# From level 64 on, a two-layer spiral scan's filler matmuls are set to 1750 streamed columns per level on average

## The chip, the cores and the metric

The kernel runs on the 8 cores of one Trainium2 chip. Each core takes 8 of the 64 images and the cores exchange nothing. The metric is the device time of the slowest core in microseconds (us), the median of several runs. The engines are named as in the profile: PE is the matrix engine (TensorE), PEld its weight loads, DVE VectorE, ACT ScalarE, POOL GpSimd, SP SyncE.

## The reference

Four layers follow each other on a tensor of 64 images of 32x32 cells with 128 channels. Layers 0 and 3 are scans along a spiral from the centre outwards, layers 1 and 2 are attentions over the 1024 cells of an image. A scan step is:

```
local = g[:, ci, :]
neigh = (nb * nm[None, :, None]).sum(axis=1) / nc
u = jnp.concatenate([local, neigh], axis=-1)
y_sc = jnp.tanh(u @ w1 + b1) @ w2 + b2
g = g.at[:, ci, :].set(local + y_sc[:, None] * w_y[None, :])
```

`ci` is the cell, `nb` its up to four neighbours; the hidden width is 256, held as two halves of 128. A cell needs the new values of those neighbours that come before it on the spiral.

## The kernel before, in words

The channels lie on the 128 partitions. The host groups the 1024 cells into 123 levels: all cells of a level depend only on cells of earlier levels, so a level is done at once for its cells and all 8 images. A level has 17 cells at first, 8 at levels 56 to 63, 7 at levels 64 to 71, and then fewer and fewer down to 1 at levels 120 to 122. The program runs scan 0, the two attention layers as one pipeline, and scan 1.

Since the update adds a multiple of one fixed vector to a cell, the kernel need not multiply the new state again. For each batch (a pair of levels) PE computes the products of the old state and of the neighbour sums ahead of time (`products`, L1268; `own_products` and `near_products`), DVE scales them into `ready` (L934), and per level only a short loop is left, from engine to engine:

- DVE adds the last scalar steps of the neighbours to `ready` and gets `pre` (L918, L920), for the first half of the hidden width and then for the second.
- ACT takes the tanh of each half into `hidden` (L1155).
- PE multiplies both halves with the broadcast w2 (`steps`, L1301) and tells `y_done`; the next level's L920 and L918 wait for that.
- Beside the loop DVE updates `state` (L971), and POOL adds neighbour sums for later levels (`near`, L744, L751 and L624).

A fp32 matmul shows as two records in the trace, so `steps` of one level is `x4`. The outermost cells form a tail whose products are taken at once: at level 86 `tail_products` of the old state, at level 89 those of the neighbour sums (both L1290, 248 columns). In scan 0 alone DVE also prepares the attention's weights, the last part (`join_heads`, L909 to L914) at level 90.

PE's queue is written by hand in `scan(n)`. After the steps and the products of a level come `idle_products` (L1308): matmuls of a zero bf16 tile, 512 columns each, whose result nobody reads. How many is set by `fill(lv)`: it counts the columns that the level streams anyway (4 passes for fp32), takes them from a wanted number (3600 up to level 31, 2600 up to 55, 2000 from 56 on) and rounds the rest up to whole matmuls of 512. PE works in order, so a level's `steps` starts only when the idle matmuls issued before it have streamed. At the end of scan 0 PE waits for the last `updated` and goes on with the attention's first projections (L1405).

Of the kernel before, what the change touches and what calls it, by code (L numbers as in the profile page):

```python
# [16 lines left out]
SIDE = 32  # L17
# [4 lines left out]
BANK = 512  # L22
CORES = 8
IMAGES = BATCH // CORES
# [45 lines left out]
LEVELS = max(LEVEL.values()) + 1  # L70
MEMBERS = [sorted((c for c in LEVEL if LEVEL[c] == lv), key=RING.get) for lv in range(LEVELS)]
WIDE = IMAGES * max(len(m) for m in MEMBERS)

BATCHED = [[c for c in m if c not in TAIL] for m in MEMBERS]
# [308 lines left out]

WARM_IMAGES = 5
WARM = [20, 14]
FILL_EARLY, FILL_MIDDLE, FILL_LATE = 3600, 2600, 2000

TAIL_OWN, TAIL_NEAR, TAKE_TAIL = TAIL_BATCH - 2, TAIL_BATCH + 1, TAIL_BATCH + 2

# [9 lines left out]
def late_count(n, batch):  # L399

    per = [len(sums) + len(edges) for sums, edges in LATE_SUMS]
    return n * sum(per) + sum(per[:batch + 1])
# [17 lines left out]
def starts(lv):  # L420

    return lv < len(BATCH_OF) and BATCHES[BATCH_OF[lv]].start == lv


def fill(lv):

    columns = (2 * len(MEMBERS[lv]) + 4 * len(BATCHED[lv])) * 4 * IMAGES
    wanted = FILL_EARLY if lv < SIDE else FILL_MIDDLE if lv < 56 else FILL_LATE
    return max(0, -(-(wanted - columns) // BANK))


def is_job(i):
# [37 lines left out]
def network(nc, ctx, t):  # L470
# [774 lines left out]
    def _(pe):  # L1245

        def weigh_reach(n):

            pe.wait_ge(scan_weights_ready, (n + 1) * (2 + HALVES))
            for h in range(HALVES):  # L1250
                mm = nc.tensor.matmul(reach_ps[:, h:h + 1], w1_sum[n][:, tile(h)], wy_col[n][:], start=(h == 0), stop=True,
                                      skip_group_check=True)
            mm.then_inc(reach_raw, 1)
# [18 lines left out]
        def own_products(n, batch):  # L1272

            positive(pe, ready_done, HALVES * (n * len(BATCHES) + batch - 2))
            products(n, batch, w1_own[n], state[n % 2])

        def near_products(n, batch):

            pe.wait_ge(late_summed, late_count(n, batch))
            if BATCHES[batch].start in CHUNK_STARTS[1:]:  # L1280

                pe.wait_ge(chunk_summed, chunk_count(n, CHUNK_STARTS.index(BATCHES[batch].start)))
                pe.wait_ge(outer_summed, (n + 1) * len(OUTER_SUMS))
            products(n, batch, w1_sum[n], near).then_inc(products_done, 1)

        def tail_products(n, weights, source):

            first, wide = PLACE[TAIL[0]], IMAGES * len(TAIL)
            for h in range(HALVES):
                mm = nc.tensor.matmul(tail_ps[:, h * wide:(h + 1) * wide].rearrange("p (n b) -> p n b", b=IMAGES),  # L1290
                                      weights[:, tile(h)], by_cell(source, first, 1, len(TAIL)),
                                      start=source is not near and h == 0, stop=source is near, skip_group_check=True)
            return mm

        def steps(n, lv):

            positive(pe, updated, n * LEVELS + lv - 2)
            wide = IMAGES * len(MEMBERS[lv])
            for h in range(HALVES):
                pe.wait_ge(tanh_done, HALVES * (done(n, lv) - 1) + h + 1)  # L1300
                mm = nc.tensor.matmul(y_ps(lv)[:, 0:wide], w2_wide[n][h][:], hidden[lv % 2][h][:, 0:wide],  # L1301
                                      start=(h == 0), stop=(h == HALVES - 1))
            mm.then_inc(y_done, 1)

        def idle_products(count):

            for m in range(count):
                nc.tensor.matmul(idle_ps, idle[:, 0:P], idle[:], start=True, stop=True)  # L1308

        def scan(n):  # L1310

            pe.wait_ge(copied, n * IMAGES + WARM_IMAGES)
            idle_products(WARM[n])
            pe.wait_ge(copied, (n + 1) * IMAGES)
            for batch in range(3):
                own_products(n, batch)

            for engine in SHARES:
                pe.wait_ge(first_summed[engine], (n + 1) * len(GROUPS) * len(FIRST_SUMS[engine]))
            for batch in range(2):  # L1320
                near_products(n, batch)
            for lv in range(LEVELS):
                steps(n, lv)
                if starts(lv + 2):
                    near_products(n, BATCH_OF[lv + 2])
                if starts(lv + 3):
                    own_products(n, BATCH_OF[lv + 3])
                if lv == TAIL_OWN:
                    tail_products(n, w1_own[n], state[n % 2])
                if lv == TAIL_NEAR:  # L1330

                    pe.wait_ge(late_summed, late_count(n, BATCH_OF[TAIL_BATCH]))
                    tail_products(n, w1_sum[n], near).then_inc(tail_done, 1)
                idle_products(fill(lv))
                if n == 0 and lv == 45:
                    weigh_reach(1)

# [131 lines left out]
        pe.wait_ge(ones_filled, 2)  # L1469
        weigh_reach(0)  # L1470
        scan(0)
        pe.wait_ge(heads_ready, HEADS_READY)

# [5 lines left out]

        pe.wait_ge(out_ready, 2 * JOBS)  # L1480
        scan(1)


# [27 lines left out]
```

## Time and profile before

| | |
|---|---|
| time, median of 3 runs | 969.9 us (969.62 to 970.7) |
| profiled execution, its own time | 969.57 us |
| its span (slowest core, core 3) | 968.0 us |
| spans of the 8 cores | 963.5 to 968.0 us |
| mean granted TensorE clock of the cores | 0.989 to 0.995 |
| scan 0, levels 64 to 122 (core 3) | 193.7 to about 292 us |
| scan 1, levels 64 to 122 (core 3) | 867.0 us to the end |
| busy share of the span | PE 94%, DVE 65%, ACT 49%, POOL 47% |
| share of the chain that ended last | PE 76%, POOL 8%, issue 7%, DVE 5% |
| idle matmuls (L1308) | 710, 204.4 us busy, 14% of the chain |

Times in the trace are us from the span's start, on core 3 where nothing else is said. A granted clock of 1.00 is the full 2.4 GHz, 0.50 is 1.2 GHz. The time lies 1.6 us above the span of the same execution. A period below is the time from one level's first tanh to the next level's.

### The profile page before, as it was taken

The numbers are of one execution on the slowest core, as the hardware profiler recorded it, in microseconds if no ns is written. First come the engines' busy times: TensorE is split into PE (matmuls) and PEld (weight loads), VectorE is DVE, ScalarE is ACT, GpSimd is POOL, SyncE is SP. The second block draws the span as 40 slices with busy tenths as digits, with TensorE's granted clock in tenths as the row PEclk, the third lists the DMA queues.
The fourth block names the chain that finished last, engine by engine and source line by source line (L and its number), as shares of the span: only waits on it lengthen the run. The fifth ranks groups of instructions, "written<-read, shape, count | busy, mean of one in ns | idle before, by whom it ended". The sixth has DMA issues, their size and how long they took to land.

```text
span 968.0 us, 20725 instructions; the slowest of 8 cores (963.5 to 968.0 us)
## 1 busy us (share of the span) xinstructions
PE 913.4 (94%) x4662; PEld 609.5 (63%) x4662; DVE 632.2 (65%) x2282; ACT 471.0 (49%) x1081; POOL 451.0 (47%) x1244
## 2 busy tenths in 40 slices
PE   0799999999999899999999999999989999999998
PEld 0588788777764355555555555544468878877775
DVE  0777766666547577777777777776377766655463
ACT  0422222333334577878888888887422222233332
POOL 0746564553100255555555555556664655455210
PEclk9899999999999899999999999999989999999999
DMA  8000000000000000000000000000000000001112
GB/s 201 5 2 1 1 2 2 1 2 2 1 2 22 13 14 13 13 13 13 13 13 13 13 13 13 13 13 2 2 1 2 1 1 3 1 12 38 31 45 55
DMA packets 19413, 15.07 MB, mean 16 GB/s; under 512 B 7904, under 2 KB 16096, under 8 KB 19296
## 3 DMA queue, kind: packets, MB, share of 16 engines
q1 hardware_dynamic: 17056, 13.22, 5.5%
q10 hardware_dynamic: 2240, 0.53, 0.3%
q8 instruction: 44, 0.72, 0.3%
q14 instruction: 73, 0.60, 0.2%
HBM read 5.22 MB, written 4.33 MB: 10 GB/s over the span
## 4 chain that ended last, share of the span: by engine, by line
PE 76%; POOL 8%; issue 7%; DVE 5%; DMA 2%; ACT 2%; ACTq 0%; POOLq 0%; DVEq 0%
PE psum L1268 24%; PE psum L1308 14%; PE psum L1301 10%; PE psum L1382 10%; PE psum L1350 4%; PE psum L1405 3%; POOL probs_low L777 2%; PE psum L1364 2%; PE psum L1390 2%; PE psum L1419 2%; PE psum L1388 2%; PE psum L1387 2%; DMA b2wy<-L_conv_b 2%; DVE near L624 1%; POOL near L624 1%
## 5 line engine op out<-in xcount | busy, mean ns | idle before, releaser
L1155 ACT ACTIVATE hidden<-pre,reach 128x40 f32<-128x40 f32 (+14 forms) x488 | 144.6, 342 | 344.1 <-DVE pre L918 256.0
L777 POOL TENSOR_TENSOR probs_low<-probs,probs_high 128x512 fp32r<-128x512 f32 x128 | 164.0, 1281 | 160.3 <-DVE probs_high L1034 157.2
L744 POOL TENSOR_TENSOR near<-near,state 128x8 f32<-128x8 f32 (+4 forms) x528 | 120.7, 250 | 236.6 <-DVE state L971 230.6
L1308 PE MATMUL psum<-idle 128*128 128x512 bf16 x710 | 204.4, 391 | 6.9 <-ACT state L1108 5.7
L1007 DVE TENSOR_REDUCE top<-psum 128x1 f32<-128x1024 f32 x128 | 156.6, 1225 | 65.9 <-PE psum L1364 63.7
L1301 PEld LDWEIGHTS psum<-hidden,w_wide 128*128 128x128 f32 x984 | 142.6, 191 | 57.3 <-issue 36.9
L1183 ACT ACTIVATE psum<-psum,top 128x1024 f32<-128x1024 f32 x128 | 139.4, 1089 | 40.4 <-DVE top L1007 40.3
L1177 ACT ACTIVATE probs<-psum 128x512 f32<-128x512 f32 x256 | 138.5, 595 | 40.5 <-PE psum L1350 39.8
L1268 PE MATMUL psum<-near,w_sum 128*128 128x32 f32 (+8 forms) x728 | 149.1, 353 | 3.8 <-POOL near L751 1.8
L1301 PE MATMUL psum<-hidden,w_wide 128*128 128x40 f32 (+15 forms) x984 | 144.2, 268 | 4.3 <-ACT hidden L1155 3.8
L1268 PE MATMUL psum<-state,w_own 128*128 128x32 f32 (+8 forms) x728 | 145.0, 347 | 0.0
L1382 PE MATMUL psum<-probs,v 128*128 128x512 f32 x256 | 137.7, 620 | 2.1 <-DVE state L1054 1.8
L1268 PEld LDWEIGHTS psum<-near,w_sum 128*128 128x128 f32 x728 | 112.4, 205 | 10.9 <-issue 6.7
L1308 PEld LDWEIGHTS psum<-idle 128*128 128x128 bf16 x710 | 76.0, 114 | 58.7 <-issue 17.5
L1268 PEld LDWEIGHTS psum<-state,w_own 128*128 128x128 f32 x728 | 109.6, 198 | 3.7
L934 DVE TENSOR_SCALAR ready<-psum,reach_inverse,b_inverse 128x240 f32<-128x240 f32 (+14 forms) x236 | 86.4, 408 | 32.6 <-PE psum L1268 30.8
L918 DVE TENSOR_TENSOR pre<-psum,ready 128x32 f32<-128x32 f32 (+14 forms) x476 | 84.8, 211 | 26.6 <-PE psum L1301 25.3
L1387 PE MATMUL psum<-probs_high,v_high 128*128 128x512 f32 x128 | 101.6, 793 | 0.0
L971 DVE SCALAR_TENSOR_TENSOR state<-psum,wy_col,state 128x16 f32<-128x16 f32 (+8 forms) x400 | 99.6, 285 | 2.5 <-PE psum L1301 2.1
L920 DVE SCALAR_TENSOR_TENSOR pre<-psum,ready 128x16 f32<-128x16 f32 (+1 forms) x182 | 31.2, 173 | 76.3 <-PE psum L1301 70.2
L1034 DVE CAST probs_high<-probs 128x512 fp32r<-128x512 f32 x128 | 54.3, 424 | 35.2 <-ACT probs L1177 33.4
L624 POOL TENSOR_TENSOR near<-state,near 128x16 f32<-128x16 f32 (+29 forms) x226 | 71.4, 347 | 2.0
(106 smaller groups left out, 900.6 us busy)
## 6 DMA issues: line engine op xcount, KB each, us to landing
state<-x_cells SPq DMA_DIRECT2D x8, 512.0 KB, 11.2
kq<-kq SPq DMA_DIRECT2D x32, 128.0 KB, 2.3
y_cells<-state SPq DMA_DIRECT2D x7, 512.0 KB, 3.2
kq<-shift_row SPq DMA_DIRECT2D x64, 4.0 KB
y_cells<-state SPq DMA_DIRECT2D x2, 256.0 KB, 2.6
w_own<-L_conv_w ACTq DMA_DIRECT2D x2, 128.0 KB, 10.9
w_sum<-L_conv_w ACTq DMA_DIRECT2D x2, 128.0 KB, 11.8
shift_row<-turned SPq DMA_DIRECT2D x16, 8.0 KB, 1.4
```

What stands on the lines that cost most here:

```text
L744: nc.gpsimd.tensor_tensor(target, target, by_cell(state[1 - n % 2], term, step, k), ALU.add).then_inc(late_summed, 1)
L777: nc.gpsimd.tensor_tensor(probs_low[n % 2][:], probs[u % PROBS], probs_high[n % 2][:], ALU.subtract).then_inc(probs_split, 1)
L971: ins = nc.vector.scalar_tensor_tensor(cells, rings(y_ps(lv), column, k), wy_col[n][:], cells, ALU.mult, ALU.add)
L1007: nc.vector.reduce_max(top[i % 2][:, m:m + 1], rows_ps[m % 2][:], AX_X, negate=True).then_inc(row_max, 1)
L1155: nc.scalar.activation(hidden[lv % 2][h][:, 0:wide], source[:, h, 0:wide], ACT.Tanh, scale=reach[n][:, h:h + 1]).then_inc(tanh_done, 1)
L1177: nc.scalar.activation(probs[u % PROBS], keys_ps[u % 2], ACT.Exp).then_inc(probs_ready, 1)
L1183: nc.scalar.activation(rows_ps[m % 2][:], rows_ps[m % 2][:], ACT.Exp, bias=top[i % 2][:, m:m + 1], accum_out=total[i % 2][:, m:m + 1]).the ...
L1268: mm = nc.tensor.matmul(out, weights[:, tile(h)], cells, start=source is not near and h + column == 0, stop=source is near, skip_group_che ...
L1301: mm = nc.tensor.matmul(y_ps(lv)[:, 0:wide], w2_wide[n][h][:], hidden[lv % 2][h][:, 0:wide], start=(h == 0), stop=(h == HALVES - 1))
L1308: nc.tensor.matmul(idle_ps, idle[:, 0:P], idle[:], start=True, stop=True)
L1382: nc.tensor.matmul(mix_ps, v[i % 2][:, t], probs[u % PROBS], start=(m == 0), stop=False).then_inc(mixed, 1)
L1387: nc.tensor.matmul(mix_ps, v_high[i % 2][:, t], probs_high[n % 2][:], start=False, stop=False)
```

## The change

Up to level 63 nothing changes. From level 64 on the wanted number is 1750 instead of 2000, and the rest is not rounded up for each level: the difference to 1750 is added to an account, as many whole matmuls of 512 as the account holds are issued, and what remains goes on to the next level. The counts are worked out once for all levels (`FILLS`). The same counts hold for both scans.

```
-FILL_EARLY, FILL_MIDDLE, FILL_LATE = 3600, 2600, 2000
+FILL_EARLY, FILL_MIDDLE, FILL_LATE, FILL_LAST = 3600, 2600, 2000, 1750
...
-def fill(lv):
-
-    columns = (2 * len(MEMBERS[lv]) + 4 * len(BATCHED[lv])) * 4 * IMAGES
-    wanted = FILL_EARLY if lv < SIDE else FILL_MIDDLE if lv < 56 else FILL_LATE
-    return max(0, -(-(wanted - columns) // BANK))
+def fills():
+
+    counts, owed = [], 0
+    for lv in range(LEVELS):
+        columns = (2 * len(MEMBERS[lv]) + 4 * len(BATCHED[lv])) * 4 * IMAGES
+        if lv < 64:
+            wanted = FILL_EARLY if lv < SIDE else FILL_MIDDLE if lv < 56 else FILL_LATE
+            counts.append(max(0, -(-(wanted - columns) // BANK)))
+        else:
+            owed += FILL_LAST - columns
+            counts.append(max(0, owed // BANK))
+            owed -= BANK * counts[-1]
+    return counts
...
-                idle_products(fill(lv))
+                idle_products(FILLS[lv])
```

The counts that the two functions give, for levels 64 to 122 (columns: what the level streams without filler, by the code's own count):

| levels | columns | idle matmuls before | idle matmuls now |
|---|---|---|---|
| 64 to 71 | 1344 | 2 each | 0 1 1 1 0 1 1 1 |
| 72 to 79 | 1152 | 2 each | 1 1 1 2 1 1 1 1 |
| 80 to 87 | 960 | 3 each | 2 1 2 1 2 1 2 2 |
| 88 to 95 | 768, 832 | 3 each | 1 2 2 2 2 2 2 1 |
| 96 to 103 | 640 | 3 each | 3 2 2 2 2 2 3 2 |
| 104 to 111 | 448 | 4 each | 2 3 2 3 2 3 3 2 |
| 112 to 119 | 256 | 4 each | 3 3 3 3 3 3 2 3 |
| 120 to 122 | 64 | 4 each | 4 3 3 |

That is 232 idle matmuls in a scan's levels instead of 299: 67 fewer in each scan. Nothing else moves on any engine. The lines of the changed file stand 11 further down (L1301 is L1312, L1268 is L1279, L1290 is L1301, L1308 is L1319).

PE's queue before, scan 0, from the steps of level 64 on (hidden: the tanh of a level, idle: the filler):

```order
L1301 MATMUL psum<-hidden_0,w_wide_0 128x56
L1301 MATMUL psum<-hidden_1,w_wide_1 128x56
L1268 MATMUL psum<-near,w_sum 128x112 x2
L1308 MATMUL psum<-idle 128x512 x2
L1301 MATMUL psum<-hidden_0,w_wide_0 128x56
L1301 MATMUL psum<-hidden_1,w_wide_1 128x56
L1268 MATMUL psum<-state,w_own 128x112 x2
L1308 MATMUL psum<-idle 128x512 x2
```

The same place in the changed kernel:

```order
L1312 MATMUL psum<-hidden_0,w_wide_0 128x56
L1312 MATMUL psum<-hidden_1,w_wide_1 128x56
L1279 MATMUL psum<-near,w_sum 128x112 x2
L1312 MATMUL psum<-hidden_0,w_wide_0 128x56
L1312 MATMUL psum<-hidden_1,w_wide_1 128x56
L1279 MATMUL psum<-state,w_own 128x112 x2
L1319 MATMUL psum<-idle 128x512
```

Level 65's steps follow directly on the products of level 64; level 65 itself is left with one idle matmul.

PE's queue before, scan 0, levels 86 (its steps, products and the tail's products) and 87:

```order
L1301 MATMUL psum<-hidden_0,w_wide_0 128x40
L1301 MATMUL psum<-hidden_1,w_wide_1 128x40
L1268 MATMUL psum<-near,w_sum 128x64 x2
L1290 MATMUL psum<-state,w_own 128x248 x2
L1308 MATMUL psum<-idle 128x512 x3
L1301 MATMUL psum<-hidden_0,w_wide_0 128x40
```

And in the changed kernel:

```order
L1312 MATMUL psum<-hidden_0,w_wide_0 128x40
L1312 MATMUL psum<-hidden_1,w_wide_1 128x40
L1279 MATMUL psum<-near,w_sum 128x64 x2
L1301 MATMUL psum<-state,w_own 128x248 x2
L1319 MATMUL psum<-idle 128x512 x2
L1312 MATMUL psum<-hidden_0,w_wide_0 128x40
```

One of the three idle matmuls between the tail's products and the steps of level 87 is gone.

## Rows read from the trace of the kernel before

**Rows 1.** Cores: span of a core, mean granted TensorE clock.

```profile
core 1: 963.5 us, clock 0.995
core 3: 968.0 us, clock 0.989
```

**Rows 2.** Page, costliest groups: the idle matmuls (count; busy us, mean ns; idle before).

```profile
L1308 PE MATMUL psum<-idle 128*128 128x512 bf16 x710 | 204.4, 391 | 6.9 <-ACT state L1108 5.7
```

**Rows 3.** Timeline of PE, levels 103 to 105 (start us, duration us, instruction, count).

```profile
261.63 0.82 PE L1308 MATMUL psum<-idle 128*128 128x512 bf16 x3
...
263.16 1.04 PE L1308 MATMUL psum<-idle 128*128 128x512 bf16 x4
264.04 0.52 PE L1301 MATMUL psum<-hidden,w_wide 128*128 128x24 f32 x4
```

**Rows 4.** Timeline of ACT, first tanh of levels 80, 81, 86, 104, 105, 112, 117, 118, 119.

```profile
219.58 0.55 ACT L1155 ACTIVATE hidden<-pre,reach 128x40 f32<-128x40 f32 x2 [1.01 <-DVE pre L918]
221.13 0.55 ACT L1155 ACTIVATE hidden<-pre,reach 128x40 f32<-128x40 f32 x2 [1.01 <-DVE pre L918]
...
229.43 0.55 ACT L1155 ACTIVATE hidden<-pre,reach 128x40 f32<-128x40 f32 x2 [1.10 <-DVE pre L918]
...
261.82 0.52 ACT L1155 ACTIVATE hidden<-pre,reach 128x24 f32<-128x24 f32 x2 [1.00 <-DVE pre L918]
263.34 0.52 ACT L1155 ACTIVATE hidden<-pre,reach 128x24 f32<-128x24 f32 x2 [1.00 <-DVE pre L918]
...
275.09 0.51 ACT L1155 ACTIVATE hidden<-pre,reach 128x16 f32<-128x16 f32 x2 [1.14 <-DVE pre L918]
...
283.43 0.51 ACT L1155 ACTIVATE hidden<-pre,reach 128x16 f32<-128x16 f32 x2 [1.17 <-DVE pre L918]
285.40 0.51 ACT L1155 ACTIVATE hidden<-pre,reach 128x16 f32<-128x16 f32 x2 [1.47 <-DVE pre L918]
286.89 0.51 ACT L1155 ACTIVATE hidden<-pre,reach 128x16 f32<-128x16 f32 x2 [0.99 <-DVE pre L918]
```

**Rows 5.** Timeline, scan 0: PE around the tail at level 86, DVE at level 91.

```profile
230.96 1.87 PE L1290 MATMUL psum<-state,w_own 128*128 128x248 f32 x4
232.66 0.83 PE L1308 MATMUL psum<-idle 128*128 128x512 bf16 x3
233.32 0.53 PE L1301 MATMUL psum<-hidden,w_wide 128*128 128x40 f32 x4
...
240.95 0.14 DVE L914 COPY kq_bias<-bk_rows 64x1 f32<-64x1 f32 x1
241.13 0.29 DVE L918 TENSOR_TENSOR pre<-psum,ready 128x32 f32<-128x32 f32 x2
```

**Rows 6.** Timeline of PE and DVE, end of scan 0.

```profile
292.00 1.02 PE L1308 MATMUL psum<-idle 128*128 128x512 bf16 x4
292.26 0.23 DVE L971 SCALAR_TENSOR_TENSOR state<-psum,wy_col,state 128x8 f32<-128x8 f32 x1 [1.07 <-PE psum L1301]
292.86 1.45 PE L1405 MATMUL psum<-state,kq_rows 128*128 128x512 f32 x3
```

**Rows 7.** Timeline of DVE and PE, level 69 and the start of 70.

```profile
202.45 0.70 DVE L934 TENSOR_SCALAR ready<-psum,reach_inverse,b_inverse 128x112 f32<-128x112 f32 x2 [0.20 <-PE psum L1268]
202.61 0.55 PE L1301 MATMUL psum<-hidden,w_wide 128*128 128x56 f32 x4
203.32 0.17 DVE L920 SCALAR_TENSOR_TENSOR pre<-psum,ready 128x16 f32<-128x16 f32 x1 [0.17 <-PE psum L1301]
```

**Rows 8.** Windows: us, PE, PEld, DVE, ACT, POOL busy (instructions), granted clock, DMA.

```profile
179.20:193.70 14.50, 14.11 (x76) 10.71 (x74) 8.40 (x45) 4.69 (x16) 8.00 (x33) 1.00 0.01 2
715.30:720.10 4.80, 3.37 (x13) 2.66 (x13) 4.70 (x21) 1.44 (x5) 3.85 (x13) 0.64 0.02 3
720.10:726.40 6.30, 5.80 (x26) 5.17 (x27) 4.53 (x23) 1.86 (x6) 2.10 (x9) 0.73 0.00 1
```

**Rows 9.** Timeline of ACT, tanh of levels 2 and 3, scan 0 and scan 1.

```profile
49.94 0.69 ACT L1155 ACTIVATE hidden<-pre,reach 128x128 f32<-128x128 f32 x2 [2.30 <-DVE pre L918]
52.27 0.69 ACT L1155 ACTIVATE hidden<-pre,reach 128x128 f32<-128x128 f32 x2 [1.63 <-DVE pre L918]
...
722.74 0.70 ACT L1155 ACTIVATE hidden<-pre,reach 128x128 f32<-128x128 f32 x2 [1.99 <-DVE pre L918]
725.88 0.40 ACT L1155 ACTIVATE hidden<-pre,reach 128x128 f32<-128x128 f32 x1 [2.45 <-DVE pre L918]
```

More of the change, by code:

```diff
@@ L422, in starts @@
     return lv < len(BATCH_OF) and BATCHES[BATCH_OF[lv]].start == lv
-def fill(lv):
-    columns = (2 * len(MEMBERS[lv]) + 4 * len(BATCHED[lv])) * 4 * IMAGES
-    wanted = FILL_EARLY if lv < SIDE else FILL_MIDDLE if lv < 56 else FILL_LATE
-    return max(0, -(-(wanted - columns) // BANK))
+def fills():
[10 more added lines that the diff above has]
+    return counts
+FILLS = fills()
 def is_job(i):
```

## The prediction

> **What bounds the kernel now.** I read the cores first: all eight run the same program, and their spans lie 4.5 us apart [rows 1], the longer with the lower mean clock. The time is 969.57 us for this execution, the span 968.0, so 1.6 us lie outside; the median of the runs, 969.9, is 0.3 above it, and I take my sum off the median.
>
> The page then shows 710 idle matmuls with 204.4 us busy [rows 2]. A busy PE says nothing of whether they cost anything: they cost where a level's `steps` stands ready and an idle matmul still streams. That is read from the timeline. Three of them stand in 0.82 us, four in 1.04, so one more takes about 0.22 [rows 3]. With four, issued from 263.16 on, `steps` of level 105 starts at 264.04, though the tanh of level 105 began at 263.34 and both halves took 0.52, to 263.86 [rows 3, 4]. The first half's products could have begun before the second half's tanh ended. Level 104 came behind three idle matmuls: its period, 261.82 to 263.34, is 1.52 us; the seven periods from 263.34 to 275.09, behind four, take 11.75, or 1.68 each [rows 4]. So there are two limits per level: a floor, the loop of DVE, ACT and PE, and above it PE's own queue. Where the queue is longer than the floor, an idle matmul taken away is worth up to 0.22; elsewhere nothing.
>
> **The change, term by term.** It removes 67 idle matmuls per scan; 67 x 0.22 would be 14.7 us per scan if all stood on the path. By stretch:
>
> - Levels 105 to 111, seven periods of 1.68 against the floor of 1.52 [rows 4]: 7 x 0.16 = 1.1 us. One or two idle matmuls go ahead of each; one (0.22) already covers the 0.16.
> - Levels 112 to 117: the five periods from 275.09 to 283.43 take 8.34, or 1.67; the floor is the 1.49 of level 118 (285.40 to 286.89), which has no products of its own ahead of it [rows 4]. 6 x 0.18 = 1.1 us. (The sixth, 1.97, holds a delay of 0.3 on DVE that nothing here touches.)
> - Levels 81 to 85: five periods in 8.30, 1.66 each, against 1.55 of level 80 [rows 4]: 5 x 0.11 = 0.5 us.
> - Level 87: the tail's products, three idle matmuls and then the steps follow without a gap [rows 5], far behind the tanh of level 87, which began at about 231. One idle matmul goes: 0.2 us. Level 90 is built the same in scan 1: 0.2. In scan 0 it gives nothing, since DVE copies weights until 241.09 and takes the sums for level 91 directly behind, at 241.13 [rows 5]; an earlier PE only waits for it.
> - End of scan 0: the last update is over at 292.49, but the four idle matmuls keep the first projection until 292.86 [rows 6]. With three, 0.2 us.
> - Levels 65, 67, 69: the steps end at 203.16, but DVE's `ready`, which the same sum needs, at 203.15 [rows 7]. Earlier steps find the second releaser 0.01 later. I take 0.1 us for the three and level 71, at most 0.4.
> - Levels 72 to 79, 88 to 104 and 118 to 122: they stand on their floors, as level 104 does; some 30 idle matmuls go there for nothing, as PE idles instead. Level 91 in scan 1 may give 0.1.
>
> Scan 0: 1.1 + 1.1 + 0.5 + 0.2 + 0.2 + 0.1 = 3.2. Scan 1, taken by the same rows: 1.1 + 1.1 + 0.5 + 0.2 + 0.2 + 0.1 + 0.1 = 3.3. Together 6.5 us. The bounds of this term: 5.5 if half of the short stretches turn on another wait (POOL's sums, DVE's `ready`), 7.2 if levels 65 to 71 give all.
>
> The price of one idle matmul is where I chose. The page gives a mean of 391 ns [rows 2], but that is from issue to the modelled end, and such matmuls overlap; by the timeline the next one starts 0.22 later. The Trainium skill (TensorE: Matmul & The Clock Gate, section "Back-to-back issue gap") has N/2.4 + 2.5 ns for matmuls in a row at full clock, 216 ns here. By the 391 the three places where a whole idle matmul counts in full (levels 87 and 90, the end of scan 0, four in all) would give 0.7 us more; by the page's figure nothing changes. I take the timeline's.
>
> **What the removed work did.** The idle matmuls keep PE streaming, and the granted clock hangs on that in this trace. Levels 56 to 63 stream 8 x 2048 columns in 14.5 us, 1130 per us, and the clock stays at 1.00 [rows 8]. Around level 0 of scan 1, 3776 columns in 4.8 us, 790 per us, PE is busy for 3.37 of 4.80; the clock is at 0.64 there and 0.73 in the 6.3 us behind it [rows 8], so it fell to 1.2 GHz in both. After the change the levels from 64 on stream 1750 in 1.5 to 1.6 us, about 1120 per us on average, like levels 56 to 63. But the account is uneven: levels 64 and 65 stream 3200 in 3.2 us (1000 per us), level 64 alone 1344 in 1.6 (840), and levels 118 and 119 3072 in 2.9 (1060, with 1280 in 1.5 for the first). These lie between the two stretches, and nothing in the trace decides them. The eight cores go through them at different times, and the slowest sets the time.
>
> What a fall costs: the period of level 2 is 2.33 us in scan 0 and 3.14 in scan 1, where the clock was low [rows 9], so 0.8 us for such a stretch in dense levels. At level 65 half the clock streams 1856 columns in 1.55 us, still under the period of 1.6, so only the steps and their wait stretch: I estimate 0.5. At the attention's start it would be more, at most the spread of the cores, 4.5 [rows 1]. I take about two falls more on the slowest core over the whole run, 1.2 us; bounds 0 and eight falls of 0.8, 6.4.
>
> The sum: 969.9 - 6.5 + 1.2 = 964.6 us. A gain of 0.5%; about 0.2% (2 us) is what a measurement of this kernel can tell from no change.
>
> **The rivals.**
>
> - *The clock holds everywhere.* Then the whole 6.5 is gained: 963.4. For it: the mean rate is that of levels 56 to 63, which held. Against it: the holes at levels 64 and 118. Chance 0.25, beside 0.5 for my forecast (one to four falls on the slowest core, 963.8 to 966.6).
> - *Another wait takes the place of PE's queue.* If the floor of levels 105 to 117 isn't reached because `ready` or POOL's sums come late, half of the 4.4 us there goes: 966.8. Against it: level 104 and levels 118 and 119 reach their floors with the same operations, and products that start earlier bring `ready` earlier too. Chance 0.08.
> - *The clock falls often.* Five to eight falls on the slowest core: 967 to 970, near no change. Chance 0.11. The Trainium skill (the same page, "Part 1: The HAM clock gate") says that half the clock is the default and activity releases it: by that rule fewer idle columns can only bring more falls, never fewer. The trace agrees in that the low clock stands where PE had gaps.
> - *Slower than before.* The same mechanism beyond its turning point: over eight falls of 0.8 us per core and the gain is spent. If in levels 64 to 122 the clock were low half the time, some 95 us in both scans, each period of 1.6 growing by 0.3, it would add 18 us: 981. For it: single levels now stream 840 to 900 columns per us, not far over the 790 that fell. Against it: such levels stand singly. Chance 0.06.
> - That the counts don't change as meant is excluded: PE's queue shows them.
>
> **How the numbers follow.** The likeliest case gives 964.6, its own range 963.4 to 966.6. For 8 in 10 I reach down to 962.4 (a term of 7.2, no fall, and a run in the lower part of the spread) and up to 968.2 (the first part of the frequent falls, the other wait). Faster by over 0.2%, under 968.0: 0.87. Within 0.2%: 0.07. Slower: 0.06.
>
> **What would show it.** Periods of 1.52 us in levels 105 to 111 and of 1.49 to 1.50 in 112 to 117, 1.55 in 81 to 85; a short wait of PE for `hidden` ahead of the steps there. Level 87's period shorter by 0.2, level 90's in scan 1 too but not in scan 0. Levels 65, 67 and 69 still near 1.7. The attention's first projection 0.2 us sooner behind the last steps of scan 0. A granted clock of 1.00 in most late levels of most cores, with single falls, if any, near levels 64 to 68 and at the end of a scan. Wrong would be: many falls spread over the late levels, or periods of 1.6 and more at full clock.

## The result: 3.1% slower, 995.8 us

| | before | after |
|---|---|---|
| median, device us | 969.8 (969.0 to 970.7, 4 runs) | 995.8 (994.9 to 1003.3, 4 runs) |
| ratio, 95% interval | | 1.031 (1.028 to 1.035) |
| profiled execution: spans of the cores | 963.5 to 968.0 | 968.9 to 994.6 |
| mean granted clock of the cores | 0.989 to 0.995 | 0.938 to 0.975 |

In some executions, whatever the kernel, one die's cores are over 1% slower than the other's at a lower clock; the ratios here and below leave those out (two of the four of the changed kernel, so 1.031 rests on 996.2 and 1003.3 us, while the two medians stand at 1.027), the medians and ranges don't.

The prediction was 964.6 us, range 962.4 to 968.2. The cores of the changed kernel, each with its span and mean granted clock (all eight were at 0.989 or above before, [rows 1] shows two of them):

```profile
core 0: 994.6 us, clock 0.938
core 1: 968.9 us, clock 0.975
core 2: 992.5 us, clock 0.948
core 3: 991.2 us, clock 0.948
core 4: 989.0 us, clock 0.952
core 5: 977.4 us, clock 0.958
core 6: 987.8 us, clock 0.957
core 7: 986.7 us, clock 0.955
```

The page's row of idle matmuls, which answers to [rows 2], shows the 134 removed and a longer mean for each that is left:

```profile
L1319 PE MATMUL psum<-idle 128*128 128x512 bf16 x576 | 192.8, 428 | 6.9 <-ACT state L1119 5.7
```

The slowest core, core 0, has both outcomes in one execution. Windows of it (start and end in us): length; PE, PEld, DVE, ACT, POOL busy; granted clock; DMA. The first two are scan 0 from level 64 to the end, the others lie in scan 1 (levels 65 to 90, 90 to 105, 105 to the end of the scan):

```profile
193.50:240.30 46.80, 44.66 (x258) 32.37 (x257) 29.09 (x181) 16.04 (x56) 20.34 (x79) 1.00 0.01 2
240.30:289.30 49.00, 46.27 (x312) 32.01 (x312) 27.10 (x198) 16.65 (x64) 6.47 (x28) 1.00 0.01 2
...
867.20:925.20 58.00, 57.97 (x241) 50.32 (x240) 22.90 (x126) 14.88 (x52) 19.86 (x77) 0.50 0.10 29
925.20:949.10 23.90, 23.28 (x157) 16.61 (x157) 14.69 (x102) 8.36 (x31) 4.58 (x19) 1.00 0.15 42
949.10:989.80 40.70, 40.65 (x159) 30.13 (x159) 12.86 (x96) 8.18 (x33) 1.88 (x9) 0.50 0.10 29
```

In scan 0 this core holds 2.4 GHz from level 64 to the end. The timeline of ACT there answers to [rows 4]: the first tanh of levels 81 and 86, of 105, 112 and 117.

```profile
220.84 0.55 ACT L1166 ACTIVATE hidden<-pre,reach 128x40 f32<-128x40 f32 x2 [1.01 <-DVE pre L929]
...
228.62 0.55 ACT L1166 ACTIVATE hidden<-pre,reach 128x40 f32<-128x40 f32 x2 [1.01 <-DVE pre L929]
...
262.29 0.52 ACT L1166 ACTIVATE hidden<-pre,reach 128x24 f32<-128x24 f32 x2 [1.04 <-DVE pre L929]
...
272.92 0.51 ACT L1166 ACTIVATE hidden<-pre,reach 128x16 f32<-128x16 f32 x2 [0.99 <-DVE pre L929]
...
280.38 0.51 ACT L1166 ACTIVATE hidden<-pre,reach 128x16 f32<-128x16 f32 x2 [0.98 <-DVE pre L929]
```

Five periods in 7.78 us are 1.56 each (1.66 before), seven in 10.63 are 1.52 (1.68), five in 7.46 are 1.49 (1.67). So the queue's share was gained where the clock held. In scan 1 of the same core it stood at 1.2 GHz for 98.7 us of these windows, in two stretches, and on to the end of the span. PE's timeline of two places on this core shows what that does to a level; first full clock, levels 114 and 115 of scan 0:

```profile
276.43 0.52 PE L1312 MATMUL psum<-hidden,w_wide 128*128 128x16 f32 x4
276.80 0.60 PE L1279 MATMUL psum<-near,w_sum 128*128 128x16 f32 x4
277.24 0.81 PE L1319 MATMUL psum<-idle 128*128 128x512 bf16 x3
277.89 0.55 PE L1312 MATMUL psum<-hidden,w_wide 128*128 128x16 f32 x4
```

Then the like level of scan 1, at half the clock, and the tanh ahead of and behind it:

```profile
970.73 1.44 PE L1319 MATMUL psum<-idle 128*128 128x512 bf16 x3
971.96 0.87 PE L1312 MATMUL psum<-hidden,w_wide 128*128 128x16 f32 x4
972.67 1.01 PE L1279 MATMUL psum<-near,w_sum 128*128 128x16 f32 x4
...
970.48 0.51 ACT L1166 ACTIVATE hidden<-pre,reach 128x16 f32<-128x16 f32 x2 [2.29 <-DVE pre L929]
973.28 0.51 ACT L1166 ACTIVATE hidden<-pre,reach 128x16 f32<-128x16 f32 x2 [2.29 <-DVE pre L929]
```

The four product records start at 276.80 and the idle matmul behind them at 277.24, 0.11 us a record; at half the clock it is 972.67 to 973.52 (the start of the next idle matmul), 0.21. The period is 2.80 us instead of 1.49, though these matmuls have only 16 columns. PE no longer has slack at a level: it is busy for 57.97 of 58.00 us in the first stretch and for 40.65 of 40.70 in the second.

### The profile page after: what moved, and what is told of

It is laid out like the page before. It is cut to its first block, busy times and chain, and to the rows that moved or that the text cites. A ratio compares the mean times of both kernels' runs of the same rounds, so it can differ in the third digit from the quotient of the medians.

```text
span 994.6 us, 20457 instructions; the slowest of 8 cores (968.9 to 994.6 us)
## 1 busy us (share of the span) xinstructions
PE 935.2 (94%) x4528; PEld 627.6 (63%) x4528; DVE 631.9 (64%) x2282; ACT 471.0 (47%) x1081; POOL 450.8 (45%) x1244
## 4 chain that ended last, share of the span: by engine, by line
PE 75%; POOL 8%; issue 7%; DVE 4%; DMA 2%; ACT 2%; ACTq 0%; POOLq 0%; DVEq 0%; SPq 0%
PE psum L1279 24%; PE psum L1312 12%; PE psum L1319 12%; PE psum L1393 9%; PE psum L1361 4%; PE psum L1416 3%; POOL probs_low L788 2%; PE psum L1375 2%; PE psum L1401 2%; PE psum L1399 2%; PE psum L1398 2%; PE psum L1430 2%; DMA b2wy<-L_conv_b 2%; POOL near L635 1%; DVE probs_high L1045 1%
## 5 line engine op out<-in xcount | busy, mean ns | idle before, releaser
L1312 PEld LDWEIGHTS psum<-hidden,w_wide 128*128 128x128 f32 x984 | 161.1, 216 | 75.5 <-issue 58.8
L1319 PE MATMUL psum<-idle 128*128 128x512 bf16 x576 | 192.8, 428 | 6.9 <-ACT state L1119 5.7
L1312 PE MATMUL psum<-hidden,w_wide 128*128 128x40 f32 (+15 forms) x984 | 162.2, 290 | 8.5 <-ACT hidden L1166 6.3
L1279 PE MATMUL psum<-near,w_sum 128*128 128x32 f32 (+8 forms) x728 | 154.3, 360 | 3.4 <-POOL near L762 1.8
L1279 PE MATMUL psum<-state,w_own 128*128 128x32 f32 (+8 forms) x728 | 151.0, 356 | 0.0
L1279 PEld LDWEIGHTS psum<-near,w_sum 128*128 128x128 f32 x728 | 118.9, 217 | 10.4 <-issue 6.1
L1279 PEld LDWEIGHTS psum<-state,w_own 128*128 128x128 f32 x728 | 117.0, 212 | 3.7
L1319 PEld LDWEIGHTS psum<-idle 128*128 128x128 bf16 x576 | 67.3, 126 | 48.3 <-issue 21.8
```

What stands on the lines that cost most here:

```text
L1279: mm = nc.tensor.matmul(out, weights[:, tile(h)], cells, start=source is not near and h + column == 0, stop=source is near, skip_group_che ...
```

## The experiments

I call a fall a stretch at 1.2 GHz. Theory A: the clock falls where a place is thin in columns, and the fall holds itself. At half the clock the fp32 records make each level longer, the same columns spread over more time, and PE streams fewer per us than before it fell (levels 65 to 89 have 43,712 columns by the code's count, over 58.0 us 750 per us, where the forecast had 1120). It ends only where columns come densely again. The rivals were: the unevenness itself, or the mean itself (B), the empty level 64 alone (C), a gain that never was there (D), and others named with their runs. All kernels differ in the counts of idle matmuls alone and compute the same output. Each was run beside the kernel before on its own chip (968.2 to 969.4 us).

**Mean 2000, remainder carried on** (261 idle matmuls per scan).

```
-FILL_EARLY, FILL_MIDDLE, FILL_LATE, FILL_LAST = 3600, 2600, 2000, 1750
+FILL_EARLY, FILL_MIDDLE, FILL_LATE, FILL_LAST = 3600, 2600, 2000, 2000
```

> The changed kernel with the mean set to 2000 instead of 1750 columns per level, remainder still carried on: 261 idle matmuls per scan instead of 232 (299 before). Theory A (a fall of the clock holds itself: at half the clock PE's fp32 records take 0.21 us each instead of 0.11, the period grows by 0.5 to 1.3 us, the same columns spread thinner, and PE is no busier by columns than before the fall): 250 columns more per level, 1250 per us, leave no stretch as thin as the ones that fell (levels 64 and 65 stream 1856 each), so no long fall, and PE's queue still comes off the path in part: 964 to 967 us, granted clock 0.98 or more on every core. Rival B (carrying the remainder, the unevenness, is what hurts, whatever the mean): single levels still get one matmul less than their neighbours, so long falls stay: over 985 us.

Measured: 995.0 us, ratio 1.026 (1.023 to 1.029). The time is against theory A and in the range of rival B. Seven cores of the profiled execution gained, one did not:

```profile
core 0: 958.3 us, clock 0.995
...
core 6: 992.4 us, clock 0.954
core 7: 961.3 us, clock 0.991
```

Core 6 fell at 242.3 us, in level 92 of scan 0, for 78.5 us; the uneven counts elsewhere started nothing in it. So there it was one place and not unevenness as such; levels 89 and 90 have two idle matmuls here instead of three, and the runs below on that place test it. With seven cores at 958 to 962 us the slowest still set 995: the metric takes one core's fall for all.

**The hole at level 64 moved to level 65** (233 idle matmuls).

```
-            counts.append(max(0, owed // BANK))
-            owed -= BANK * counts[-1]
+            counts.append(2 if lv == 64 else max(0, owed // BANK))
+            owed -= BANK * counts[-1] if lv > 64 else owed
```

> The changed kernel with two idle matmuls at level 64 instead of none, the account begun at zero behind it, so that level 65 gets none and the rest is nearly as changed (233 idle matmuls per scan). This only shifts the hole by a level and keeps the mean. Theory A: the thin stretches stay (level 65 at 1344, the stall at level 90, the ends), so long falls stay on several cores, 985 us and more. Rival C (the jump from level 63 to an empty level 64 alone starts the falls): most falls near 195 and 890 us go, and the time comes to 970 or less.

Measured: 1041.6 us (1037.0 to 1046.9, 4 runs), far slower than the changed kernel; rival C falls. The falls near level 65 did go, but others began at level 71, behind levels 65 and 69 with none, and some held through the tail at level 87. The new counts also left level 90 one idle matmul instead of the changed kernel's two, and all eight cores fell at level 91 or 92 of scan 0 (five in the changed kernel). A window of core 4, one of three falls of 119.5 us, the longest seen, levels 71 to 120 of scan 1:

```profile
909.30:1028.80 119.50, 117.53 (x475) 98.34 (x483) 44.24 (x288) 27.46 (x100) 20.59 (x84) 0.50 0.09 27
```

**Only the hole** (the counts of before, but 0 at level 64 and 1 at level 65; 296).

```
+        wanted = FILL_EARLY if lv < SIDE else FILL_MIDDLE if lv < 56 else FILL_LATE
+        counts.append(0 if lv == 64 else 1 if lv == 65 else max(0, -(-(wanted - columns) // BANK)))
```

> The counts of before at every level but two: level 64 gets no idle matmul and level 65 one, as in the changed kernel. Theory A: the clock falls there on some cores, but behind it each level streams 2368 columns, which at half the clock keep PE streaming without gaps, so it rises again within some 3 to 7 us: 969 to 972 us, and no stretch at half the clock over 10 us. Rival C (the hole alone explains the loss): 980 us or more, with stretches of tens of us at half the clock from level 65 on.

Measured: 971.6 us, ratio 1.002 (1.001 to 1.004), as A said; nine of the ten runs took 969.6 to 972.8 and one 1041.2. The clock did fall there on three cores, in the same place as in the changed kernel, and was back within 3.4 or 6.8 us. Core 2:

```profile
194.40:201.20 6.80, 6.58 (x29) 5.72 (x29) 2.90 (x16) 1.72 (x6) 3.36 (x14) 0.50 0.01 2
201.20:250.00 48.80, 47.98 (x301) 36.81 (x305) 30.24 (x194) 16.44 (x58) 18.53 (x72) 1.00 0.01 2
```

So the start of a fall costs little. What stands behind it, two idle matmuls per level here and one there, decides whether it can last. It need not: of the eleven falls that began at level 65 or 66 in the changed kernel's trace eight ended after 3.4 or 6.8 us too, the others after 23.9, 58.0 and 58.0.

**A hole late in the scan** (the counts of before, but 1 at levels 104 and 105; 293).

```
+        counts.append(1 if lv in (104, 105) else max(0, -(-(wanted - columns) // BANK)))
```

> The counts of before at every level but two: levels 104 and 105 get one idle matmul instead of four. Everything else of the late levels is as in the kernel before. Theory A: the hole starts a fall near level 106 on most cores, and unlike the hole at level 64 it is not made good, since with three or four idle matmuls and eight fp32 records per level PE needs 2.8 to 3.2 us per level at half the clock and streams at most 2304 columns in it: the low clock holds to the end of the scan, 12 to 16 levels of 1.2 to 1.5 us more, in either scan, 990 to 1010 us. Rival E (the counts of before would bring the clock back anywhere, as they do at level 64): under 975 us, no stretch over 10 us at half the clock.

Measured: 1003.1 us, ratio 1.036 (1.034 to 1.037); one of the six runs took 1062.2. All eight cores fell in scan 1 and five in scan 0, for 37.5 or 41.0 us each, from level 106 to 118 or beyond. Core 1, scan 0, with four idle matmuls per level:

```profile
264.80:305.80 41.00, 41.00 (x151) 28.20 (x151) 11.65 (x86) 7.16 (x28) 1.67 (x8) 0.50 0.00 1
```

Rival E falls, and with it any idea that the counts of before are safe in themselves. In the trace of the kernel before they started no fall in these levels; here, in the levels of few cells, they did not end one for 37 us. (This hole is also deeper than the early one; but the fall outlasts it by a dozen levels with the counts of before.)

**Trimming only what stood on the path** (one less at levels 80 to 86, 89, 90, 104 to 117; 276), and **the same with levels 89 and 90 kept** (278).

```
+TRIMMED = {*range(80, 87), 89, 90, *range(104, 118)}
...
+        counts.append(max(0, -(-(wanted - columns) // BANK)) - (lv in TRIMMED))
```

> The counts of before, with one idle matmul less only at levels 80 to 86, 89, 90 and 104 to 117, where PE's queue stood on the path: 276 per scan. No level streams under 1792 columns in its 1.5 us. Theory A: the clock holds as before (0.98 and more on every core) and the time read from the queue is gained in full: 1.1 + 1.1 + 0.5 + 0.2 (and 0.2 in scan 1) per scan, 6.0 us in all, 963.8 us. Rival D (the gain at full clock was itself an illusion, another wait takes its place): 967 to 970 us.

Measured: 995.9 us, ratio 1.027 (1.025 to 1.029): the expected time was missed by a single place. Theory A as it stood had called this kernel and the one with mean 2000 safe; it had left out PE's wait at level 90. Again seven cores at 957 to 961 us and one that fell at level 92 of scan 0:

```profile
236.00:242.90 6.90, 5.97 (x35) 4.09 (x35) 5.04 (x41) 2.62 (x8) 0.82 (x3) 1.00 0.02 4
242.90:314.60 71.70, 71.70 (x279) 54.60 (x278) 24.95 (x176) 13.60 (x52) 5.90 (x26) 0.50 0.00 1
```

> As e4_trim, but levels 89 and 90 keep their three idle matmuls (278 per scan): levels 80 to 86 and 104 to 117 give one matmul each. e4_trim and e1_mean2000 each lost one core of eight, and both at the same place: from level 92 of scan 0 on, behind the stall of level 90 where PE waits for DVE's copies. Theory A: with three there as before no core falls, all spans lie at 957 to 963 us, the time is 962 to 965 us. Rival F (levels 92 to 103 or 105 to 117 with their fewer columns start falls by themselves, and level 90 was chance): a core still falls in most executions, 990 us.

Measured: 963.8 us (963.4 to 964.9), ratio 0.995 (0.994 to 0.997). No long fall on any core; the slowest:

```profile
core 3: 961.6 us, clock 0.989
```

This is the gain read from the queue before the change, at 2 idle matmuls per scan more than a kernel that loses 3%.

**Only levels 89 and 90** (2 instead of 3; 297).

```
+        counts.append(2 if lv in (89, 90) else max(0, -(-(wanted - columns) // BANK)))
```

> The counts of before but for levels 89 and 90, which get two idle matmuls instead of three (297 per scan, 2 fewer than before). Theory A: at full clock this gives 0.2 us at most; the thin place behind the stall of level 90 in scan 0 takes the clock down from level 92 on in a core or two of most executions. There the counts of before are no help, since at half the clock a level takes 2.5 us and more: the fall holds to about the scan's end, 990 to 1000 us whenever one of the eight cores is hit. Rival F (two idle matmuls more or less at level 90 change nothing, the loss of e4_trim came from its levels 104 to 117): 968 us in all executions.

Measured: 1002.4 us, ratio 1.034 (1.032 to 1.035); one of the four runs took 1065.1. Two idle matmuls fewer in a scan of 299 cost as much as all 67. Rival F falls. Core 4 fell at 240.1 us for 81.9 us. Its PE around the end of level 90 (idle, steps of level 91 and the wait ahead of them, idle at half the clock, the next steps):

```profile
237.67 0.61 PE L1314 MATMUL psum<-idle 128*128 128x512 bf16 x2
239.20 0.60 PE L1307 MATMUL psum<-hidden,w_wide 128*128 128x32 f32 x4 [0.92 <-ACT hidden L1161]
239.64 0.70 PE L1274 MATMUL psum<-state,w_own 128*128 128x64 f32 x4
240.15 1.46 PE L1314 MATMUL psum<-idle 128*128 128x512 bf16 x3
241.41 0.91 PE L1307 MATMUL psum<-hidden,w_wide 128*128 128x40 f32 x4
```

The DVE copies that the prediction named at level 90 of scan 0 make PE wait for 0.92 us; with three idle matmuls it is 0.49, as in this row of the even account below:

```profile
239.62 0.60 PE L1308 MATMUL psum<-hidden,w_wide 128*128 128x32 f32 x4 [0.49 <-ACT hidden L1162]
```

**Only levels 64 to 79 as changed** (282).

```
-        if lv < 64:
+        if lv < 64 or lv >= 80:
```

> The changed counts at levels 64 to 79 only (mean 1750, none at 64 and 68), the counts of before from level 80 on. At full clock nothing can be gained here but 0.1 to 0.4 us per scan. Theory A: falls near level 65 on about half of the cores, holding for some cores until level 80, where three idle matmuls come back: up to 15 levels of 0.45 us, 5 to 8 us per such stretch, two scans: 970 to 980 us. Rival C' (the damage is all done from level 80 on): 969 us.

Measured: 983.4 us (976.4 to 985.1), ratio 1.014 (1.011 to 1.018), above the upper end of A's 980 and far from the rival's 969. Core 4 fell at 195.2 us and rose at 229.3, in level 81, one level behind the return of three idle matmuls:

```profile
195.20:229.30 34.10, 33.41 (x143) 29.91 (x146) 16.41 (x94) 9.02 (x32) 14.91 (x57) 0.50 0.00 1
229.30:320.00 90.70, 87.74 (x535) 58.87 (x544) 53.42 (x293) 31.01 (x99) 11.69 (x50) 1.00 0.03 7
```

**An even account** (245: 16 fewer than with mean 2000).

```
+        counts.append(max(0, -(-(wanted - columns) // BANK)) if lv < 64 or lv in range(88, 92) or lv == 122
+                      else -(-(1500 - columns) // BANK))
```

> An even account: 1 idle matmul at levels 64 to 79, 2 at 80 to 87 and 92 to 103, 3 at 88 to 91 and from 104 on, 4 at 122: 245 per scan, 16 fewer than e1_mean2000 and 13 more than the changed kernel, but no level of 64 to 103 under 1664 columns and the stall at level 90 covered as before. Theory A (falls start at thin places, whatever the mean, and hold themselves): no core falls, 962 to 965 us. Rival B' (it is the mean that counts, and 1860 columns per level is too few): at least as bad as e1_mean2000, 990 us or more.

Measured: 963.5 us (962.7 to 964.0), ratio 0.995 (0.994 to 0.996). The eight spans lie at 959.1 to 961.1 us. Fewer columns in all than the kernel with mean 2000, and 31 us faster: where they stand decides, not their mean. The two differ in evenness and at levels 89 and 90 together; that the second is what counts is shown by the two pairs above (levels 89 and 90 alone; trimmed with and without them). It gains no more than the trimmed kernel with its 33 matmuls more: by their periods the levels where those 33 stand are on the floor in both.

**The even account, and one instead of two at levels 40 to 55** (229).

```
+        counts.append(1 if 40 <= lv < 56 else max(0, -(-(wanted - columns) // BANK)) if lv < 64 or lv in range(88, 92) or lv == 122
+                      else -(-(1500 - columns) // BANK))
```

> As e8_even, and one idle matmul instead of two at levels 40 to 55 too (229 per scan). These levels stream 2240 or 2432 columns then, and PE's queue stood ahead of most of their steps: periods near 2.09 at levels 48 to 53 should come to 1.88. Theory A: no thin place arises, 16 levels of at most 0.2 us in two scans, 4 to 6 us: 957.5 to 960 us, clock 0.98 and more on all cores. Rival G (DVE's or POOL's sums hold these levels): 962 to 964 us.

Measured: 961.6 us in the median, ratio 0.992 (0.991 to 0.993); the fastest of all kernels here, but 2 us better than the last where 4 to 6 were expected. One of its six runs took 999.1. Periods did fall at some levels and grow at the next ones: level 48 takes 1.74 us instead of 2.09, level 49 2.60 instead of 2.33. Levels 49 to 52 on core 1:

```profile
163.01 0.60 ACT L1162 ACTIVATE hidden<-pre,reach 128x72 f32<-128x72 f32 x2 [1.14 <-DVE pre L927]
165.61 0.60 ACT L1162 ACTIVATE hidden<-pre,reach 128x72 f32<-128x72 f32 x2 [2.00 <-DVE pre L927]
168.21 0.60 ACT L1162 ACTIVATE hidden<-pre,reach 128x72 f32<-128x72 f32 x2 [2.00 <-DVE pre L927]
169.88 0.60 ACT L1162 ACTIVATE hidden<-pre,reach 128x72 f32<-128x72 f32 x2 [1.06 <-DVE pre L927]
```

The row of PE's neighbour products behind the steps of level 48 shows one wait that took the place:

```profile
162.91 1.45 PE L1275 MATMUL psum<-near,w_sum 128*128 128x32 f32 x8 [0.40 <-POOL near L631]
```

PE waits for POOL's neighbour sums (`near`, L631), 0.40 us, and does so again at the same place of scan 1 (0.37); the kernel before has no such wait in scan 1. That is rival G, in part; no run tried it.

**The changed kernel with two bursts** (8 idle matmuls more at levels 76 and 100; 248).

```
             owed -= BANK * counts[-1]
+    for lv in (76, 100):
+        counts[lv] += 8
```

> The changed kernel with eight idle matmuls more at levels 76 and 100 of each scan (248 per scan). At full clock they only cost: 8 x 0.22 us at four places, 7 us. Theory A (a fall goes on because the thin levels at half the clock give PE too few columns, and ends where the columns come densely again): a fall that began near level 65 ends at level 76 or 77 and not at 90, one that began at level 92 ends at level 100 or 101 and not at 118 to 122, unless a new one begins behind it. Despite 7 us of added work the time is below the changed kernel's 995: 975 to 988 us. Rival H (a fall has a length of its own, some 60 to 80 us, whatever is streamed meanwhile): the falls keep their lengths and the bursts come on top, 1005 us or more.

The profiled execution took 983.9 us, the other three 1020.2, 1053.2 and 1062.8, so the runs don't show that the bursts save time; what they did to the falls is read from the one trace. Two falls of core 0, near level 65 in either scan, ended at level 77:

```profile
195.10:219.00 23.90, 23.41 (x100) 20.69 (x100) 11.32 (x65) 6.79 (x24) 10.06 (x38) 0.50 0.00 1
...
874.30:901.60 27.30, 26.61 (x110) 22.88 (x113) 11.91 (x62) 6.95 (x24) 12.14 (x45) 0.50 0.08 22
```

The burst at level 76 proves little by them: in scan 0 the clock came back only 0.4 us into it, and in the changed kernel core 1's fall of 23.9 us (197.2 to 221.1) ended at level 77 with no burst there, while those of cores 0 and 5 passed it and held to level 90. The one at level 100 is cleaner. Core 1, two windows, and the rows of PE at the burst:

```profile
245.40:269.30 23.90, 23.90 (x95) 18.18 (x92) 9.19 (x62) 4.83 (x18) 2.70 (x11) 0.50 0.00 1
269.30:320.00 50.70, 47.71 (x283) 28.64 (x283) 30.64 (x140) 18.16 (x55) 3.23 (x15) 1.00 0.05 12
```

```profile
264.74 4.46 PE L1321 MATMUL psum<-idle 128*128 128x512 bf16 x10
268.99 0.69 PE L1314 MATMUL psum<-hidden,w_wide 128*128 128x32 f32 x4
```

Four cores (1, 2, 3 and 7) fell at levels 90 to 93 of scan 0, and all four had the clock back at level 101, after 23.9 to 30.7 us; the changed kernel's five falls that began at levels 91 and 92 held to levels 118 to 122, 64.9 to 78.5 us. Rival H falls. Three other cores fell at level 105 of scan 1, five levels past the burst, and stayed down to its end (41 to 46 us).

## Why the prediction was wrong

Point by point:

- *The gain from PE's queue* was right in place and nearly in size, where the clock held. From the first tanh of level 64 to that of level 122, core 0 took 94.4 us in scan 0 of the changed kernel (193.49 to 287.89); core 3 before took 97.4 (193.74 to 291.12). That is 3.0 us, and 0.2 more at the end of the scan, against 3.2 predicted. In scan 1 core 6 of the changed kernel ran these levels without a fall; the first and the last tanh:

```profile
889.78 0.57 ACT L1166 ACTIVATE hidden<-pre,reach 128x56 f32<-128x56 f32 x2 [1.46 <-DVE pre L929]
...
983.47 0.49 ACT L1166 ACTIVATE hidden<-pre,reach 128x8 f32<-128x8 f32 x2 [0.91 <-DVE pre L931]
```

  That is 93.7 us against 96.6 before (867.04 to 963.68 on core 3), 3.0 gained where 3.3 were predicted. The even and the trimmed account, which keep the idle matmuls of level 90 and of the scan's end, took 94.4 and 93.9 us and so gained 5.7 in both scans, where 6.1 of the 6.5 were left to gain; their times gained 4.7 and 4.4 (963.5 and 963.8 against 968.2). Where the last 1 us or so went is not shown.
- *Levels 65, 67 and 69* stayed at 1.71 us as said, *level 87* lost 0.2 (3.34 to 3.12), *level 90* of scan 0 nothing (3.97 both times).
- *Where the clock would fall* was right in part: the holes at levels 64 and 65 were named, and seven cores fell there at least once. The hole at level 118, also named, began no long fall. The place of most long falls, behind level 90 of scan 0 (five cores), was in the prediction's rows as a stall of PE on DVE's copies. It was used to say that a saved idle matmul gains nothing there, and not to ask what PE streams meanwhile.
- *What a fall costs* is the step that failed. The prediction took "two falls more" of 0.5 to 0.8 us, 1.2 us in all, from a dense level [rows 9]. In that stretch the clock came back after 3.4 us; the early levels stream 4096 columns each by the code's count. The prediction gave every fall this length. For such a fall its price held: the six cores that fell at level 65 of scan 1 for 3.4 us took 94.2 to 94.3 us for levels 64 to 122, 0.5 to 0.6 more than core 6. But others held for 24 to 78 us. The number of falls was about as taken, one to three per core and two on core 0; core 0's two, 98.7 us and more, made its scan 1 from level 64 on 129.8 us long (864.80 to 994.6), against 101.0 before (867.04 to 968.0). So the term of 1.2 us measured some 30 on the slowest core.
- *The reason for the size per level* was wrong too. "1856 columns in 1.55 us, still under the period of 1.6" counted columns only. Up to level 117 each level has eight fp32 records or more, and each takes 0.21 us at half the clock, however narrow; the period at most of levels 66 to 80 became 2.05 to 2.1, at 113 to 117 2.80. The estimate of 0.5 fits one early level (2.11 instead of 1.61 at level 66); the rival's 0.3 a level was too small, above all late in the scan (1.1).
- *The rival "slower"* had the mechanism, with low clock in half of the late levels and 18 us, and got 0.06. The argument against it was that thin levels stand singly. The experiments show that one thin place can be enough, where the levels behind it don't end the fall.
- The rule of the Trainium skill on the default clock (TensorE: Matmul & The Clock Gate, Part 1) was weighed for the number of falls only. It bears as well on the way back, which by it takes activity: the traces agree in this, that the falls of over 20 us ended behind levels with more idle matmuls than their neighbours (75; with the early hole moved also 82 and 83; with the counts of before from level 80 on also 80), at the tail's products (86, 89), from level 118 on, where products cease, or at a burst (100), or they ran to the scan's end.

Shown by experiment: a fall starts at a thin place and not from the mean (levels 89 and 90 alone; the even account against mean 2000), what follows decides whether it can hold (the early hole against the late one and against the changed counts at levels 64 to 79), a burst ends it (the four falls at level 100, in one execution), and without it the gain is there. Argued from the traces, and not tested apart, is that columns per us, rather than something else that goes with idle matmuls, is what the clock follows. Open is why only some cores fall at a place, why some falls passed a denser place that ended others, and how much of levels 40 to 55 POOL holds.

## What to carry to other kernels

Filler work that keeps a clock up is not priced by its mean but at its thinnest place, and by what the chip would do after a fall: ask whether the work at half the clock is dense enough to bring the clock back, and if it isn't, treat every thin place as costing the rest of the stretch. Take filler away only where the queue stands ahead of the loop, and not next to a place where the engine waits for another: here it was worth about 0.2 us (level 90 of scan 1) and cost 33. On eight cores that don't wait for each other a rare fall on one core is the time.

## What the hardware showed that was not expected

- A stretch at half the clock can last 119.5 us with PE busy for 117.5 of it. A busy PE did not bring the clock back where much of its time went into narrow fp32 matmuls.
- Narrow fp32 records go from 0.11 to 0.21 us each when the clock halves, 16 columns or 56. The Trainium skill (TensorE: Matmul & The Clock Gate, section "LDWEIGHTS") gives a weight load its columns divided by 1.2 in ns, an estimate of 107 ns for 128 columns. On core 0 the fp32 loads of the steps start 109 ns apart at full clock, which agrees, but 216 ns apart at half; one such load's own record lasts 189 ns and 333 ns. So here the figure does not hold at both levels of the clock. Whether the loads are what spaces the records is not tested.
- Two idle matmuls of 0.22 us each, taken from levels 89 and 90, moved the kernel by 33 us (969.4 to 1002.4).
